# A residual stack of two LSTMs, an RNN and a mixture of experts: new start, new passage between the recurrences, later slots for the mixing

## The chip, the cores and the metric

The kernel runs on one core of one Trainium2 chip. The metric is the device time of one execution in microseconds (us); three runs of the kernel before gave 1411.74, 1411.96 and 1417.23 us, with a median of 1411.96 us.

## What is computed

`x` is [8 batches, 256 steps, 256 features]. Four layers run one after the other, each added to its input: an LSTM (L0) along the steps, a plain tanh RNN (L1) along the steps, a mixture of four experts and one shared expert (L2), and a second LSTM (L3) along the steps.

```
x = x + LSTM(x, h0 = cond)                    # z = x@Wx + b + h@Wh; 256 steps, one after the other
x = x + RNN(x, h0 = cond)                     # h = tanh(x@Wx + b + h@Wh)
gate = [mean(x), mean(head+proprio), mean(wrist+proprio)] @ gate_w + gate_b
gate = gate * (1 + scale) + shift             # scale, shift = silu(cond) @ time_w + time_b
w    = the two largest of softmax(gate), divided by their sum
x = x + sum_e w_e * mask_e * gelu(x@ew1_e + b)@ew2_e + shared expert
x = x + LSTM(x, h0 = cond)
```

The gate needs the mean over all 256 steps, so the second LSTM can't start before the first one and the RNN have ended. The expert products themselves need no gate, only `x` of their block of steps.

## The kernel before, in words

**Order.** Each engine has its own program, written out by hand in five blocks: `sync` (L433), `tensor` (L561), `scalar` (L840), `vector` (L964) and `gpsimd` (L1374). They meet by semaphores alone, and each engine takes its instructions in order. The 256 steps are eight blocks of 32; a step's number within its block is its *slot*.

**One LSTM step** is 32 products of 128x16 in half precision on TensorE (`lstm_step`, L601; weights and state are split into a high and a low part), a sum on VectorE (L1051), two tanh on ScalarE (L853, L860), and small VectorE operations that end with the low part of `h` (L1080), twice a step, once for each half of the features. Every eight slots `lay_xz` (L591) puts the input's share of the next eight steps into the accumulators of the steps. In the first recurrence the RNN follows the LSTM one step behind (`rnn_step`, L636).

**What fills TensorE.** Between the steps TensorE does large products of 128x256: in the first 63 steps the input products of the later blocks of L0 and L1, then the 1152 expert products of L2. One product is two records in the profile. A planner (L116 to L202) says how many go into each *unit* (a unit is a step, or a part of the passage): `room(u)` is 3 in the first recurrence and 4 in the second, less what else the unit does (`other_products`, L126), and `ROOM_DRAIN = 8` in the one unit between the recurrences. From step 226 (`L3_STEP + 2`) on, eight units also do `first_h`, the product of L3's `Wh` with the condition.

**The start (L444 to L457, L703 to L724, L1162 to L1190, L1374 to L1390).** SP loads `Wh` of L0 first, then the first block of `x`, eight small tables of biases, `Wx`, and the two RNN matrices. GpSimd makes the identity matrix. TensorE waits for tables and identity, transposes the tables and `x`, does the 16 input products of block 0 (32 records), the product of `Wh` with the condition (`first_h`), the RNN's products, then `lay_xz` and step 0 as an ordinary step. The largest weight, which sets the scale of the split, is found by VectorE within the partitions and by GpSimd across them (`spread_max`, L1382). VectorE splits the weights (`split_first`, L1021).

**The passage between the recurrences (L1283 to L1345, L776 to L798, L944 to L946).** VectorE ends the residual of the last block, sums it over the steps, forms the three means, TensorE multiplies them with `gate_w` and also computes `silu(cond) @ time_w`; VectorE does the softmax, a rank of the four scores in six comparisons, and the weights, one operation waiting for the other (`then`, L968). Then come seven mixing operations on whole blocks (`combine`, L409: four experts of block 0 take 2 x 4 - 1), 16 input products of L3 (32 records), their biases, the condition's share (`add_first_h`, L1036), `lay_xz`, and step 256 as an ordinary step.

**In the second recurrence** VectorE mixes block n + 1 while block n runs. One `combine` operation is done at the end of each slot from `COMBINE_SLOT` on, and TensorE begins with the input products of block n + 1 in slot 20:

```
816     lstm_step(T + s, 2, slot, wh16_3)
  ...
821     if slot == PRODUCTS_SLOT_3:                      # 20
822         pe.wait_ge(x2_op, combined_before(n + 2))    # all mixing operations of block n + 1
  ...
829     for r in rs: x_product(...)
831     expert_products(SECOND + s)
```

```
1362    lstm_step(T + s, slot, None)
1365    if 0 <= slot - COMBINE_SLOT < COMBINE_OPS[n + 1]:
1366        combine(dve, n + 1, slot - COMBINE_SLOT)
1367    if slot == HALF_BLOCK + 3: take_x3(n, 0, HALF_BLOCK)    # slot 19
```

`COMBINE_OPS` is 2 x (experts of the block) - 1. Two of the experts are masked on a third of the steps, so blocks 0, 1, 3 and 4 have four experts (7 operations) and blocks 2, 5, 6 and 7 have five (9 operations).

Of the kernel before, what the change touches and what calls it, by code (L numbers as in the profile page):

```python
# [37 lines left out]
P = 128  # L38
# [12 lines left out]
LOAD_SLOT = 7  # L51
LOAD_SHARED_SLOT = 12
COMBINE_SLOT = 10
# [3 lines left out]
ROOM_DRAIN = 8  # L57
# [6 lines left out]
def cond_residual_kernel(nc, x, cond_1024, L0_Wx, L0_Wh, L0_b, L1_Wx, L1_Wh, L1_b, gate_w, gate_b, time_w, time_b,  # L64
# [52 lines left out]
    SECOND = T + RNN_LAG  # L117
# [56 lines left out]
    def act_filled(n, fill):  # L174
        return 1 + 3 * (n - 1) + fill // 2 + 1

    def dve_filled(n, fill):
        return FILLS + 2 * (n - 1) + fill // 2 + 1
# [48 lines left out]
    with ExitStack() as ctx:  # L227
# [20 lines left out]
        half_b = sb("half_b", [P, HALVES * GATES])  # L248
# [10 lines left out]
        w_top = sb("w_top", [P, 3])  # L259
# [23 lines left out]
        first_h3 = sb("first_h3", [P, GATES * COLS])  # L283
# [9 lines left out]
        sums = sb("sums", [P, 3, HALVES, B])  # L293
        gate_in = sb("gate_in", [P, 3, HALVES, B])
# [24 lines left out]
        bulk = [psum("bulk0"), psum("bulk1")]  # L319
        early_banks = [bulk[0], bulk[1], down_ps, up_ps[1]]  # L320
        assert len(early_banks) == EARLY_BANKS

        def early_bank(n, fill):
# [3 lines left out]

        xz_dram = nc.dram_tensor("x_products", [BLOCKS, P, EARLY_FILLS, BANK], F32, kind="Internal").ap()
# [7 lines left out]
        consts, pool_c = sem("consts"), sem("pool_consts")  # L336
        vec_ps, vec_ready = sem("vec_ps"), sem("vec_ready")

        w_max_ready, w_top_ready, high_ready, wh_split, w1_split, wh3_split = (
            sem(n) for n in ("w_max_ready", "w_top_ready", "high_ready", "wh_split", "w1_split", "wh3_split"))  # L340
# [3 lines left out]
        h0_z, h0_added = sem("h0_z"), sem("h0_added")  # L344
# [16 lines left out]
        g_dve, g_act, g_pe, g_chain, g_shifted = (  # L361
            sem(n) for n in ("gate_dve", "gate_act", "gate_pe", "gate_chain", "gate_shifted"))
        wb_ready = sem("wb_ready")

        y_loaded = [sem(f"y_loaded{e}") for e in range(NE)]
        x2_op = sem("x2_op")
# [25 lines left out]

        def rnn_z_of(slot):
# [10 lines left out]
        COMBINE_OPS = [2 * len(ACTIVE[n]) - 1 for n in range(BLOCKS)]  # L404
# [29 lines left out]
        def _(sp):  # L434
# [9 lines left out]
            sp.dma_start(wh[:], L0_Wh.rearrange("(k p) n -> p k n", p=P)).then_inc(wh_in, 16)  # L444
            load_x(0)
            for name, src in (("eb1", eb1.rearrange("e (j p) -> (e j) p", p=P)),
                              ("sb1", sb1.rearrange("(j p) -> j p", p=P)),
                              ("eb2", eb2.rearrange("e (j p) -> (e j) p", p=P)),
                              ("sb2", sb2.rearrange("(j p) -> j p", p=P)),
                              ("L0_b", L0_b.rearrange("(j p) -> j p", p=P)),  # L450
                              ("L3_b", L3_b.rearrange("(j p) -> j p", p=P)),
                              ("L1_b", L1_b.rearrange("(j p) -> j p", p=P)),
                              ("cond", cond_1024.rearrange("b (j p) -> (b j) p", p=P))):
                sp.dma_start(rows[ROWS[name]:ROWS[name] + src.shape[0], :], src).then_inc(rows_in, 16)
# [36 lines left out]
            def load_xz(n):  # L491
# [4 lines left out]
                sp.wait_ge(z_ready, HALVES * BLOCK * (n - 1))  # L496
# [6 lines left out]
            for s in range(T):  # L503
# [11 lines left out]
                if s == T - 4:  # L515
                    sp.wait_ge(wh3_split, 1)
                    sp.wait_ge(h0_z, 2)
# [4 lines left out]
            def load_weighted(n):  # L522

                if n > 0:
                    sp.wait_ge(x2_op, combined_before(n))
                else:

                    sp.wait_ge(z_ready, HALVES * T)
# [14 lines left out]

            load_weighted(0)
# [871 lines left out]
```

## Time and profile before

| | us |
|---|---|
| median of three runs | 1411.96 |
| the profiled execution, its own time | 1417.43 |
| its span, first to last instruction | 1415.7 |
| TensorE busy (share of the span) | 1308.6 (92%) |
| VectorE busy | 1139.9 (81%) |
| ScalarE busy | 616.8 (44%) |
| GpSimd busy | 1.9 (0%) |
| mean granted TensorE clock | 0.933 of full speed |

The profile lists busy time by engine, the stretches of the span, the chain of waits, and groups of instructions by line. Matmuls overlap, so their durations add up to more than the time that they take; the spacing of their starts is what counts. A clock of 1.00 is 2.4 GHz, 0.50 is 1.2 GHz. The clock column reads 1.00 before its first record, at about 20 us, whatever the clock was.

### The profile page before, as it was taken

Reading aid. Unit: us, or ns where it says so; the run is one execution under the profiler, and the core shown is the slowest. Engines: PE = TensorE matmul, PEld = TensorE weight load, DVE = VectorE, ACT = ScalarE, POOL = GpSimd, SP = SyncE. Lnnn points to the kernel's source line nnn. Section 1 sums busy time; section 2 is a strip of 40 time slices with the busy share of each in tenths; the row PEclk is TensorE's granted clock in tenths of the full one; section 3 lists DMA queues with packets and bytes.
Section 4 is the critical chain, followed back from the end, with each engine's and each line's share of the span. In section 5 each row is a group of like instructions: output and inputs, shape, how many; then the busy total and the mean of one; then the engine's idle time right before and its main releaser. Section 6 shows DMA issues by size and latency. Waiting matters only on the chain.

```text
span 1415.7 us, 60184 instructions
## 1 busy us (share of the span) xinstructions
PE 1308.6 (92%) x23831; PEld 1155.2 (82%) x23831; DVE 1139.9 (81%) x8294; ACT 616.8 (44%) x2723; POOL 1.9 (0%) x10
## 2 busy tenths in 40 slices
PE   6999999999999999999969999999999999986543
PEld 5788889889889888988858888888888888875443
DVE  4898888888888788887858878888787888878875
ACT  0344444444444445443414444444544444443332
POOL 0000000000000000000000000000000000000000
PEclk8899999999999999987989999999999999996555
DMA  2545120010101001100110010010101001010000
GB/s 91 166 152 165 70 86 17 18 48 11 47 11 48 11 10 55 40 11 2 41 60 17 10 62 10 29 35 10 55 10 47 25 15 57 10 62 3 9 3 9
DMA packets 30326, 57.91 MB, mean 41 GB/s; under 512 B 3336, under 2 KB 13148, under 8 KB 29276
## 3 DMA queue, kind: packets, MB, share of 16 engines
q1 hardware_dynamic: 30044, 54.07, 11.4%
q8 instruction: 186, 3.05, 0.9%
q14 instruction: 96, 0.79, 0.2%
HBM read 34.67 MB, written 19.40 MB: 38 GB/s over the span
## 4 chain that ended last, share of the span: by engine, by line
PE 85%; DVE 9%; ACT 3%; issue 2%; POOL 0%; DVEq 0%; POOLq 0%
PE z_half L564 32%; PE up L564 19%; PE down L564 19%; PE bulk L564 7%; PE z_rnn L564 7%; DVE zs L1051 1%; ACT cell L853 1%; DVE h_seq L1075 1%; ACT tanh_c L860 1%; DVE prod L1057 1%; DVE o_scaled L1068 1%; DVE h L1080 1%; DVE cell L1063 1%; DVE h L1076 1%; DVE rnn_h L426 0%
## 5 line engine op out<-in xcount | busy, mean ns | idle before, releaser
L564 PEld LDWEIGHTS z_half<-h,wh 128*128 128x128 f16 x16384 | 483.2, 97 | 159.1 <-DVE h L1080 96.1
L564 PE MATMUL z_half<-h,wh 128*128 128x16 f16 x16384 | 495.5, 170 | 69.8 <-DVE h L1080 67.6
L853 ACT ACTIVATE cell<-zs 128x32 f32<-128x32 f32 x1024 | 219.1, 230 | 589.1 <-DVE zs L1051 589.1
L1051 DVE TENSOR_REDUCE zs<-z_half 128x32 f32<-128x64 f32 x1024 | 216.1, 225 | 166.9 <-PE z_half L564 163.2
L564 PE MATMUL up<-x,up_w 128*128 128x256 f32 x1152 | 312.1, 393 | 0.0
L564 PE MATMUL down<-hid,down_w 128*128 128x256 f32 x1152 | 312.1, 394 | 0.0
L860 ACT ACTIVATE tanh_c<-cell 128x8 f32<-128x8 f32 x1024 | 214.9, 210 | 164.9 <-DVE cell L1063 125.5
L564 PEld LDWEIGHTS up<-x,up_w 128*128 128x128 f32 x1152 | 206.1, 191 | 21.1
L564 PEld LDWEIGHTS down<-hid,down_w 128*128 128x128 f32 x1152 | 206.0, 191 | 21.0
L1057 DVE SCALAR_TENSOR_TENSOR prod<-cell 128x16 f32<-128x16 f32 x1024 | 176.0, 172 | 50.8 <-ACT cell L853 3.8
L1080 DVE TENSOR_TENSOR h<-h_seq,h 128x8 f16<-128x8 f32 x1024 | 170.6, 167 | 10.0 <-issue 0.2
L1063 DVE SCALAR_TENSOR_TENSOR cell<-prod 128x8 f32<-128x8 f32 x1024 | 170.7, 167 | 8.8
L1075 DVE TENSOR_TENSOR h_seq<-o_scaled,tanh_c 128x8 f32<-128x8 f32 x1024 | 171.4, 167 | 2.4 <-issue 1.7
L1068 DVE TENSOR_SCALAR o_scaled<-cell 128x8 f32<-128x8 f32 x1024 | 169.3, 165 | 0.2
L1076 DVE TENSOR_TENSOR h<-o_scaled,tanh_c 128x8 f16<-128x8 f32 x1024 | 163.6, 160 | 1.2 <-issue 1.1
L564 PE MATMUL bulk<-x,wx 128*128 128x256 f32 x400 | 116.0, 422 | 6.9 <-DVE x L424 5.7
L888 ACT ACTIVATE hid<-up,vec 128x256 f32<-128x256 f32 x288 | 118.5, 462 | 0.0
L564 PE MATMUL z_rnn<-h,w 128*128 128x16 f16 x2048 | 88.8, 170 | 1.1 <-DVE h L1080 1.1
L564 PE MATMUL z_rnn<-rnn_h,w 128*128 128x16 f16 x2040 | 88.3, 169 | 0.0
L564 PEld LDWEIGHTS bulk<-x,wx 128*128 128x128 f32 x400 | 75.4, 205 | 15.6 <-issue 7.3
L564 PE MATMUL z_half<-xz,ident_z 128*128 128x256 f32 x256 | 73.1, 412 | 3.1 <-DVE zs L1051 1.7
L564 PEld LDWEIGHTS z_rnn<-h,w 128*128 128x128 f16 x2048 | 72.4, 96 | 1.9 <-issue 1.5
(147 smaller groups left out, 688.5 us busy)
## 6 DMA issues: line engine op xcount, KB each, us to landing
expert_out<-y SPq DMA_DIRECT2D x36, 256.0 KB, 2.0
x_products<-y SPq DMA_DIRECT2D x30, 256.0 KB, 2.5
wh<-expert_out SPq DMA_DIRECT2D x28, 256.0 KB, 5.7
xz<-x_products SPq DMA_DIRECT2D x6, 1024.0 KB, 4.9
up_w<-in_L_cond_ew_dram SPq DMA_DIRECT2D x4, 1024.0 KB, 8.6
down_w<-in_L_cond_ew_dram SPq DMA_DIRECT2D x4, 1024.0 KB, 9.0
x_rows<-in_x_dram SPq DMA_DIRECT2D x16, 128.0 KB
wx<-in_L_cond_Wx_dram SPq DMA_DIRECT2D x2, 1024.0 KB, 6.2
```

The costliest lines, as they stand in the source:

```text
L564: return nc.tensor.matmul(out_ap, lhsT, rhs, start=start, stop=stop, skip_group_check=True)
L853: nc.scalar.activation(cell[:, m, 1:1 + GATES].rearrange("p g b -> p (g b)"), zs[:, m].rearrange("p g b -> p (g b)"), ACT.Tanh, scale=gate ...
L860: nc.scalar.activation(tanh_c[:, m], cell[:, m, 0], ACT.Tanh, scale=0.5).then_inc(cell_tanh, 1)
L888: last = nc.scalar.activation(hid[:, q % 4, j * TOK:(j + 1) * TOK], up_ps[q % 2][:, j * TOK:(j + 1) * TOK], ACT.Gelu_apprx_tanh, bias=bias)
L1051: nc.vector.reduce_sum(zs[:, m], z_of(slot, m).rearrange("p g a b -> p g b a"), AX_X).then_inc(zs_ready, 1)
L1057: nc.vector.scalar_tensor_tensor(prod[:, m], cell[:, m, 2:4], 1.0, cell[:, m, 0:2], ALU.add, ALU.mult).then_inc(prod_ready, 1)
L1063: nc.vector.scalar_tensor_tensor(cell[:, m, 0], prod[:, m, 0], 0.5, prod[:, m, 1], ALU.mult, ALU.add).then_inc(cell_ready, 1)
L1068: nc.vector.tensor_scalar(o_scaled[:, m], cell[:, m, GATES], 1.0, H_SCALE / 2, ALU.add, ALU.mult).then_inc(o_ready, 1)
L1075: nc.vector.tensor_tensor(h_seq[:, slot, m], o_scaled[:, m], tanh_c[:, m], ALU.mult).then_inc(h_parts, 1)
L1076: nc.vector.tensor_tensor(h16[:, m, 0], o_scaled[:, m], tanh_c[:, m], ALU.mult).then_inc(h_parts, 1)
L1080: nc.vector.tensor_tensor(h16[:, m, 1], h_seq[:, slot, m], h16[:, m, 0], ALU.subtract).then_inc(h_ready, 1)
```

## The change

- **Start.** Step 0 of each recurrence has no products: `h` is zero, so ScalarE takes the gates straight from `xz` (`first_gates`). The identity comes from a row of zeros with a one, written to DRAM and read back with another stride, on ScalarE's queue; so do the eight tables. SP loads `x` first, then `Wh` in two halves. `first_h_product` puts the condition's share into the four accumulators before the input products, which add to it; the maximum across partitions is found by a transposition, a reduction on VectorE and a product with ones (`max_row`, `max_spread`) instead of on GpSimd. ScalarE does the high part of the weights' split. `WARM_PRODUCTS` is 0: the loop over it does nothing.
- **First recurrence.** `silu(cond)`, its product, the four combinations of `gate_w` and the constants of the ranking are made in steps 70 to 78; most sums over the last block in steps 244 to 254. `other_products` takes 3 instead of 2 in the eight units of `first_h3`.
- **Passage.** `SECOND = T + 3` units, with `MIDDLE_ROOMS = (0, 0, 0)`. The gate is summed by TensorE from the ready sums and the last two steps; the ranking is two comparisons of 8x16; the mixing of block 0 is done for each half of the features, so that the input products of the first half start before the second half is mixed; the shared expert is added while the gate is found. The condition's share is laid into the accumulators beforehand.
- **Second recurrence.** `LOAD_SLOT` goes from 7 to 10, `LOAD_SHARED_SLOT` from 12 to 16, `COMBINE_SLOT` from 10 to 12. `PRODUCTS_SLOT_3` stays at 20.

```
-LOAD_SLOT = 7
-LOAD_SHARED_SLOT = 12
-COMBINE_SLOT = 10
+LOAD_SLOT = 10
+LOAD_SHARED_SLOT = 16
+COMBINE_SLOT = 12
-ROOM_DRAIN = 8
+MIDDLE_ROOMS = (0, 0, 0)
+WARM_PRODUCTS = 0
...
-    SECOND = T + RNN_LAG
+    SECOND = T + len(MIDDLE_ROOMS)
...
-            return 2 * (slot % LAID == LAID - 1) + (slot % LAID == RNN_LAG) + 2 * (first_h3_at(u) is not None)
+            return 2 * (slot % LAID == LAID - 1) + (slot % LAID == RNN_LAG) + 3 * (first_h3_at(u) is not None)
...
-        if u == DRAIN:
-            return ROOM_DRAIN
+        if DRAIN <= u < SECOND:
+            return MIDDLE_ROOMS[u - DRAIN]
...
-        COMBINE_OPS = [2 * len(ACTIVE[n]) - 1 for n in range(BLOCKS)]
+        COMBINE_OPS = [0] + [2 * len(ACTIVE[n]) - 1 for n in range(1, BLOCKS)]
...
-            sp.dma_start(wh[:], L0_Wh.rearrange("(k p) n -> p k n", p=P)).then_inc(wh_in, 16)
             load_x(0)
...
+            sp.dma_start(wh[:, 0], L0_Wh[0:P]).then_inc(wh_first_in, 16)
+            sp.dma_start(wh[:, 1], L0_Wh[P:D]).then_inc(wh_in, 16)
             sp.dma_start(wx[:], L0_Wx.rearrange("(k p) n -> p k n", p=P)).then_inc(wx_in, 16)
...
+            pe.wait_ge(consts, 1)
+            for n in range(WARM_PRODUCTS):
+                mm(up_ps[1][:, 0:P], ones[:], ones[:], True, True)
+
             pe.wait_ge(rows_in, 16 * 8)
-            pe.wait_ge(consts, 2)
+            pe.wait_ge(ident_in, 16)
             nc.tensor.transpose(up_ps[0][:, 0:NROWS], rows[0:NROWS, :], ident[0:NROWS, 0:NROWS]).then_inc(vec_ps, 1)
-            transposes(0, bulk[0])
-
+            transposes(0, up_ps[1])
+            pe.wait_ge(vec_ready, 1)
+            pe.wait_ge(wh_first_in, 16)
+            pe.wait_ge(wh_in, 16)
+            first_h_product(0)
+            first_h_product(1)
+            max_row(0)
+            first_h_product(2)
+            first_h_product(3)
+            max_spread(0)
             pe.wait_ge(wx_in, 16)
...
+                if fill == 0:
+                    max_row(1)
+                if fill == 1:
+                    max_spread(1)
...
-                if lstm:
-                    lstm_step(s, 1, slot, wh16)
+                if 0 < s < T:
+                    lstm_step(s, slot, wh16)
...
+            logits = z1[0:B, 0:E]
+            pe.wait_ge(rnn_zs_ready, T)
...
+            expert_products(T)
+            pe.wait_ge(rnn_tanh, T)
...
+            pe.wait_ge(spread_ready, 1)
+            mm(z1[:, 2 * P:2 * P + E * B], ones[0:B, :], spread[:].rearrange("p e b -> p (e b)"), True,
+               True).then_inc(wb_ps, 1)
...
+            for k in range(HALVES):
+                pe.wait_ge(x2_first, k + 1)
+                for fill in range(FILLS):
+                    for j in range(2):
+                        c = gate_column(2 * (fill % 2) + j, fill // 2)
+                        last = mm(tb(start_banks[fill][:, j * TOK:(j + 1) * TOK]), wx[:, k, c:c + P], x2[:, 0, :, k, :],
+                                  False, k == 1)
...
+            pe.wait_ge(mid_act, 2)
+            pe.wait_ge(mid_dve, 2)
+            lay_xz(0, 0, 1, z_before(T))
...
-                lstm_step(T + s, 2, slot, wh16_3)
-                if slot == 0:
+                if s > 0:
+                    lstm_step(T + s, slot, wh16_3)
+                if slot == 0 and n > 0:
...
+            act.wait_ge(seed_ready, 1)
+            act.dma_start(ident_dram, seed[:]).then_inc(seed_out, 16)
...
+                act.dma_start(rows[ROWS[name]:ROWS[name] + src.shape[0], :], src).then_inc(rows_in, 16)
+                if name == "L3_b":
+
+                    act.wait_ge(seed_out, 16)
+                    act.dma_start(ident[:], ident_dram.rearrange("p n -> (p n)")[0:P * P].rearrange("(p n) -> p n", p=P)
+                                  ).then_inc(ident_in, 16)
...
             def lstm_step(step, slot, rnn):
 
-                z_sum(step, slot, 0)
-                z_sum(step, slot, 1)
+                if step not in (0, T):
+                    z_sum(step, slot, 0)
+                    z_sum(step, slot, 1)
```

## Rows read from the trace of the kernel before

**Rows 1.** Head of the page.

```profile
span 1415.7 us, 60184 instructions
```

**Rows 2.** Columns: stretch in us, L1080 busy (count), clock, DMA share, GB/s.

```profile
100.00:600.00 500.00, 64.30 (x386) 1.00 0.14 47
...
740.00:1264.00 524.00, 66.63 (x400) 1.00 0.09 30
...
1314.00:1410.00 96.00, 11.99 (x72) 0.50 0.02 5
...
628.90:641.20 12.30, 1.33 (x8) 0.50 0.06 23
...
651.20:655.20 4.00, 0.33 (x2) 0.53 0.01 4
```

**Rows 3.** Timeline of TensorE at the start: start us, us, instruction.

```profile
12.13 0.38 PE L705 MATMUL up<-ident,rows 84*128 84x84 f32 x1 [12.13 <-POOL ident L1379]
...
14.56 9.88 PE L564 MATMUL bulk<-x,wx 128*128 128x256 f32 x32 [1.20 <-DVE x L1124]
...
24.28 4.41 PE L564 MATMUL down<-vec,wh 128*128 128x8 f32 x32
...
28.54 2.05 PE L564 MATMUL up<-x,w 128*128 128x256 f32 x4
...
33.66 2.05 PE L564 MATMUL z_half<-xz,ident_z 128*128 128x256 f32 x4
...
38.05 0.31 PE L564 MATMUL z_half<-h,wh 128*128 128x16 f16 x6 [0.65 <-DVE h L1080]
```

**Rows 4.** Input products from 14.5 to 19.8, then 20.2 to 24.2 us: min/median/max ns.

```profile
L564 PE MATMUL bulk<-x,wx x12: 634/634/766, 14.6 to 19.4; 128*128 128x256 f32 x12
...
L564 PE MATMUL bulk<-x,wx x20: 379/379/527, 19.8 to 24.1; 128*128 128x256 f32 x20
```

**Rows 5.** DMA issues by line: KB each, us to landing.

```profile
w<-in_L_cond_Wh_dram SPq DMA_DIRECT2D x1, 256.0 KB, 7.9
```

**Rows 6.** Timeline of VectorE in the passage.

```profile
707.86 0.17 DVE L1080 TENSOR_TENSOR h<-h_seq,h 128x8 f16<-128x8 f32 x1
...
709.76 0.59 DVE L1249 TENSOR_REDUCE sum_parts<-x 128x16 f32<-128x256 f32 x1
...
713.76 0.15 DVE L1305 COPY gs<-bulk 8x8 f32<-8x8 f32 x1 [1.06 <-PE bulk L564]
...
719.24 0.19 DVE L1333 COPY wb<-bulk 128x32 f32<-128x32 f32 x1 [0.72 <-PE bulk L564]
...
734.62 0.88 DVE L1132 TENSOR_SCALAR xz<-bulk,vec 128x256 f32<-128x256 f32 x2 [0.85 <-PE bulk L564]
```

**Rows 7.** Timeline of TensorE in the passage.

```profile
724.87 9.71 PE L564 MATMUL bulk<-x,wx 128*128 128x256 f32 x32 [5.67 <-DVE x L424]
...
736.00 1.10 PE L564 MATMUL z_half<-xz,ident_z 128*128 128x256 f32 x4 [1.41 <-issue]
...
739.55 0.95 PE L564 MATMUL z_half<-h,wh 128*128 128x16 f16 x32
```

**Rows 8.** The passage: PE, PEld, DVE, ACT, POOL busy (count), clock, DMA, GB/s.

```profile
716.40:724.80 8.40, 0.63 (x2) 0.49 (x2) 6.84 (x18) 0.25 (x2) 0.00 (x0) 0.50 0.00 0
...
724.80:730.00 5.20, 5.13 (x12) 4.17 (x13) 0.88 (x2) 0.00 (x0) 0.00 (x0) 0.50 0.47 151
```

**Rows 9.** Timeline of VectorE, block 1 of the second recurrence, slots 18 to 20.

```profile
870.52 0.69 DVE L424 TENSOR_TENSOR x<-x,w 128x512 f32<-128x512 f32 x1
...
873.14 0.67 DVE L1354 SCALAR_TENSOR_TENSOR rnn_xz<-h_seq,x 128x128 f32<-128x128 f32 x2
...
875.67 0.17 DVE L1080 TENSOR_TENSOR h<-h_seq,h 128x8 f16<-128x8 f32 x1
```

**Rows 10.** Timeline of TensorE, the same stretch, slots 20 and 21.

```profile
873.80 1.11 PE L564 MATMUL bulk<-x,wx 128*128 128x256 f32 x4
...
875.62 0.95 PE L564 MATMUL z_half<-h,wh 128*128 128x16 f16 x32
```

More of the change, by code:

```diff
@@ L579, in transposes, with x_product @@
                 last.then_inc(xT_ps, 1)
-            def x_product(bank, fill, r, rhs, done):
+            def x_product(bank, fill, r, rhs, done, first=True):
                 j, k = r // HALVES, r % HALVES
@@ new lines, in _ @@
+            for slot in (BLOCK - 2, BLOCK - 1):
+                for k in range(HALVES):
+                    mm(logits, h_seq[:, slot, k], span_w[:, 3, k], False, False)
+            expert_products(T)
+            pe.wait_ge(rnn_tanh, T)
+            for slot in (BLOCK - 2, BLOCK - 1):
+                for k in range(HALVES):
+                    last = mm(logits, rnn_h[:, (BLOCKS - 1) % 2, slot, k], span_w[:, 2, k], False,
+                              slot == BLOCK - 1 and k == 1)
+            last.then_inc(logits_ps, 1)
@@ L989, in find_power @@
                 dve.wait_ge(w_top_ready, n + 1)
[L990 removed]
+                done = chain(nc.vector.tensor_scalar(w_pow[:, one], top_banks[n][:, P:P + 1], W_LEAST, None, ALU.max))
                 dve.wait_ge(scale_chain, done)
@@ L1182, in _ @@
-            take_fill(0, 3, 0)
-            take_fill(0, 3, 1)
-            split_first()
-            dve.wait_ge(h0_z, 1)
-            dve.wait_ge(dve_fill, FILLS)
-            add_first_h(down_ps[:, 0:GATES * COLS])
-            start_lstm()
-            dve.wait_ge(scale_chain, done)
-            split_low(up_scale[:, 1:2], w1[:], w1_16[:]).then_inc(w1_split, 1)
+            for gate in range(GATES):
+                cols = slice(gate * D, (gate + 1) * D)
+                if gate == 2:
+                    max_of_row(1)
+                dve.wait_ge(first_high, gate + 1)
+                last = split_low(gate_factor(0, gate), wh[:, :, cols], wh16[:, :, :, cols])
@@ L1192, in prepare_l3, with split_rnn_low @@
+            last.then_inc(wh_split, 1)
+            for j in range(2):
+                take_fill(0, 1, j)
+            find_scales(1, find_power(1))
+            for j in range(2):
+                take_fill(0, 3, j)
+            def split_rnn_low():
+                dve.wait_ge(first_high, GATES + 2)
+                split_low(up_scale[:, 1:2], w1[:], w1_16[:]).then_inc(w1_split, 1)
             def prepare_l3(i):
@@ L1283, in _ @@
             end_x1(BLOCKS - 1, 1)
-            sum_piece(BLOCKS - 1, 1)
-            dve.wait_ge(sum_part, sum(len(parts) for parts in SUM_PIECES))
-            then(nc.vector.reduce_sum(sums[:].rearrange("p n h b -> p n (h b)"),
-                                      sum_parts[:].rearrange("p n i c -> p n c i"), AX_X))
-            head, wrist, proprio = (sums[:, n] for n in range(3))
-            lengths = [b_ - a for a, b_ in SPANS]
-            then(nc.vector.tensor_tensor(gate_in[:, 1], head, proprio, ALU.add))
@@ L1345, in _, with then @@
-            start_lstm()
+            chained = [3]
+            def then(ins):
+                chained[0] += 1
+                ins.then_inc(g_chain, 1)
+                return chained[0]
+            logits, shifted, score, top = gs[:, 16:20], gs[:, 8:12], gs[:, 20:24], gs[:, 28:32]
+            gt, eq, count = (compared[:, i] for i in range(3))
+            rank = gs[:, 24:28]
+            of_i, of_j = (logits[:, None, :].to_broadcast([B, E, E]), logits[:, :, None].to_broadcast([B, E, E]))
@@ new lines, in _ @@
+            dve.wait_ge(g_chain, done)
+            nc.vector.tensor_scalar(shifted, logits, gs[:, 40:41], None, ALU.subtract).then_inc(g_shifted, 1)
+            dve.wait_ge(g_chain, done_eq)
+            done = then(nc.vector.tensor_tensor(eq, eq, before[:], ALU.mult))
+            dve.wait_ge(g_chain, done)
+            done = then(nc.vector.tensor_tensor(count, gt, eq, ALU.add))
+            dve.wait_ge(g_chain, done)
+            done_rank = then(nc.vector.reduce_sum(rank, count, AX_X))
+            dve.wait_ge(g_tanh, 1)
@@ L1347, in take_x3 @@
+            for fill in (1, 3):
+                dve.wait_ge(mid_ps, fill + 1)
+                for j in range(2):
+                    last = take_gate(start_banks[fill], xz[:, 0, fill], fill, j, "L3_b")
+                last.then_inc(mid_dve, 1)
+            XB = -1
             def take_x3(n, a, b_):
```

533 lines of the change are left out of this document (340 added, 193 removed).

## The prediction

> **What bounds the kernel now.** I read the head of the page, then the last VectorE operation of a step (two a step, so a count gives the length of a step), then the timelines of the start, of the passage between the recurrences and of slots 18 to 21 of a block. The span of 1415.7 us [rows 1] is 512 steps in a chain, a start and a passage. A step takes 500/193 = 2.59 us in the first recurrence and 524/200 = 2.62 in the second while TensorE has products to do, and 96/36 = 2.67 near the end without products, at half clock, with the laying-in of every eighth step in it [rows 2]. So steps hardly depend on TensorE's clock unless products stand in the way: four steps of the stretch that prepares L3 take 12.3/4 = 3.08 us and one takes 4.0, at half clock [rows 2]. Step 1 begins at 38.05 [rows 3], and the passage takes from 708.03, the last `h` [rows 6], to 739.55, the first products of step 257 [rows 7]: 31.5 us. Anything before the first step or in the passage is paid in full; so is anything that a step waits for.
>
> The profiled execution (1417.43) lies 0.39% above the median of 1411.96. I sum differences against the profiled one and apply the sum to the median. A measurement here can tell about 0.5%, or 7.1 us, from no change.
>
> **Start.** Before, TensorE waits until 12.13 for GpSimd's identity [rows 3]. That and GpSimd's maximum go. Instead the tables and the identity ride ScalarE's queue; ten issues there delay nothing, as ScalarE has no other work yet. The new gate is `Wh`, now issued behind 256 KB of `x`. No row shows that order: a transfer at the tail of this queue took 7.9 us to land [rows 5], so I put `Wh` at 9 us, between 7 and 12. Then TensorE does, in order:
> - the condition's products, 32 records: 4.41 us mostly at full clock [rows 3], so up to 8.8 at half; I take 6.8, plus 0.4 for the maximum: 16.2;
> - the 32 input records. Before they take 9.88 us [rows 3], the first 12 at 634 ns and then 20 at 379 [rows 4]: the clock rises some 5.5 us after their first one. The same now: 26.0;
> - the RNN's products, 28.54 to 33.66 at half clock [rows 3], 2.6 at full; laying-in 0.9 to the next product; transposing the next `x` 0.6: 30.1.
>
> Beside it the last biases (0.88) and step 0 without products (less than one step of 2.59) end by 29.5. So step 1 begins at 30.1 instead of 38.05: **-8.0 us**. Bounds: 0 if everything runs at half clock (13.7 for the input records, then 5.1 and 2.0), -10.5 if `Wh` lands at 7.
>
> **First recurrence.** Four reductions like L1249's 0.59 us [rows 6] and some gate operations enter VectorE, six records TensorE. A mixing operation of 0.69 us in a step [rows 9] leaves steps at 2.62, so most is hidden in VectorE's idle time; bounds 0 and 2.4, I take **+1.0**. In the L3 stretch the planner's arithmetic gives six units (226 to 230, 232) no product where they had one: 6 x (3.08 - 2.59) = -2.9, and +0.3 for the maximum now on TensorE: **-2.6**. Bounds: -4, and +3 if the longer drought costs two more steps of 4.0 instead of 2.6.
>
> **Passage**, from the last `h` at 0:
> - Gate values at VectorE: 713.76 or 5.7 before [rows 6]. Everything from the sum at 709.76 to the gate products is a chain of VectorE operations that goes, 2.9 us, and the RNN's last sums are no longer added first: 2.3.
> - Weights: 5.7 us to the end of the copy at 719.24 [rows 6], 23 dependent operations of some 0.2 and a small product. Now 13: 2.6 + 1.1 = 3.7. Done at 6.0. The expert outputs are already there: no store is pending in this part, so SP issues the loads about when the last step begins.
> - Mixing before TensorE can start: 719.24 to 724.87 = 5.6 [rows 6, 7]; now half the features, six operations of 0.43: 2.6. First product at 8.7 instead of 16.8.
> - 32 records, 9.71 us before [rows 7], half clock for the first 5.2 [rows 8]. With TensorE idle from 2 to 8.7 I expect the same. The second half is mixed by 11.3, and TensorE needs it at 12 at the earliest. 18.4; last biases 0.88 [rows 6]: 19.3.
> - Laying-in 0.9 (1.10 with its tail [rows 7]). Then, as step 256 has no products of its own, four expert products (1.75) stand in front of step 257 in TensorE's queue: 22.0.
>
> 22.0 against 31.5: **-9.5**. Bounds: -11 if the clock rises sooner, -2.6 if all of it stays at half clock. The 14 products that move into the second recurrence make it end four steps later at 2.62 instead of 2.67 or a little less: **+0.2**.
>
> **Second recurrence: a new wait.** This decides the sign. With `COMBINE_SLOT` at 12, nine mixing operations fill slots 12 to 20; before, slots 10 to 18, and the last (L424) starts at 870.52 [rows 9], 3.3 us before TensorE's slot-20 products at 873.80 [rows 10]. Now it runs at the *end* of slot 20, after that step's `h`, while TensorE waits for it in slot 20 ahead of its products. Behind that wait stand four records of input products, four of expert products, and the products of step 21; VectorE's sums and both tanh of step 21 wait for these.
> - The last `h` of slot 20 starts at 875.67 and the mixing (0.69) follows at once [rows 9], to 876.45. TensorE starts at 876.5 and needs 1.71 for eight records at full clock: step 21 starts at 878.2, not 875.62 [rows 10]: +2.6.
> - In slot 19 the eighth operation (0.69) now meets `take_x3` (0.67, at 873.14) [rows 9]. One of them just fits, two push step 20 by +0.74.
>
> 3.3 us for each of the blocks 2, 5 and 6; for block 7 there are no expert products by then, but the input products run at half clock: 3.5. Together **+13.5**; blocks of four experts end at slot 18 and pay nothing. Bounds 10.5 and 13.5. TensorE then has some 3 us without large products, and in the passage its clock is low after a gap [rows 8]. A fall costs up to (4.0 - 2.6) = 1.4 us a step for a step or two. I take half of three pauses, **+2.5**, between 0 and 10. The loads' later slots cost nothing: SP is bound to stores, not slots.
>
> **Sum**: -8.0 + 1.0 - 2.6 - 9.5 + 0.2 + 13.5 + 2.5 = -2.9; 1411.96 - 2.9 = **1409**. The forecast's own range is 1403 to 1416.
>
> **Rivals.**
> - *The wait in slot 20 costs nothing* (the mixing is done sooner than the program order says). Without 13.5 and 2.5 the sum is -18.9: 1393. For it: VectorE has some idle time each step. Against: L1366 stands behind the whole step. Chance 0.13.
> - *The clock.* Pauses of TensorE, with nothing to bridge them: the start and the passage stay at half clock, and all four pauses drop it. Start 0, passage -2.6, pauses +10: 0 + 1.0 - 2.6 - 2.6 + 0.2 + 13.5 + 10 = +19.5, 1431. It decides where the input products run: from the 13th record on at 634 ns instead of 379. For it: the start and the passage have new waits between the records. Against: both times 20 of 32 records ran at 379 [rows 4, 8]. Chance 0.11.
> - *The start gains nothing*: `Wh` lands at 12 and the products stay cold. +5.1: 1417. Chance 0.13.
>
> The Trainium skill ("TensorE: Matmul & The Clock Gate", HAM oscillation) says that a matmul engine left to wait between bursts begins each burst at half clock, and advises closing the gaps; it speaks against empty units in the passage. By that rule alone the time would be that of the second rival. The trace agrees for a burst's first 5.2 us [rows 8], which are in the sum already.
>
> **How the numbers follow.** The forecast has 0.62, of which 0.13 lies below 1404.9. Faster: 0.13 + 0.13 = 0.26. Slower: the second rival and a part of the third, 0.14. Same: 0.60. The range 1396 to 1418 holds the forecast, most of the third rival and the edge of the first; the second is left out.
>
> **What would show it.** Right: step 1's products at 30 and step 257's some 22 us after the last `h`; in blocks 1, 4, 5 and 6 of the second recurrence slot 20's input products wait for L424 and step 21 is 5.2 to 6 us long; the other blocks have no such step. Wrong: no idle time of TensorE in slot 20 (first rival); 634 ns for all 32 records (second); `Wh` as releaser at 12 us (third).

## The result and the profile after

The changed kernel takes 1422.30 us (median of 8 runs, 1420.74 to 1424.1). Beside it on the same chip the kernel before took 1414.59 (8 runs, 1411.43 to 1417.23): ratio 1.0052, 95% interval 1.0039 to 1.0065. The forecast was 1409 with a range of 1396 to 1418. So the change makes the kernel slower by about half a per cent, and the time lies above the range.

The page's head, of the profile after (to compare with [rows 1]); this execution took 1421.3 us:

```profile
span 1419.2 us, 60155 instructions
...
PE 1310.8 (92%) x23812; PEld 1158.1 (82%) x23812; DVE 1132.6 (80%) x8292; ACT 618.5 (44%) x2734; POOL 0.4 (0%) x5
```

The shares of busy time tell nothing: they are those of before. The stages do. Each ends with the last low part of `h` of a step (L1080 before, L1224 after), as in [rows 2]:

| stage | before, us | after, us | measured | predicted |
|---|---|---|---|---|
| start, to the end of step 1 | 40.92 | 36.53 | -4.4 | -8.0 |
| steps 2 to 224 | 580.26 | 582.55 | +2.3 | +1.0 |
| steps 225 to 255 (L3 stretch) | 86.85 | 85.30 | -1.6 | -2.6 |
| passage, end of step 255 to end of step 257 | 34.36 | 24.28 | -10.1 | -9.5 |
| steps 258 to 511 | 665.33 | 682.95 | +17.6 | +16.2 |
| last step to the end | 7.93 | 7.57 | -0.4 | 0 |
| sum | 1415.7 | 1419.2 | +3.5 | -2.9 |

**The start after**, TensorE's timeline (start, duration, operation, count, idle time before and its releaser), to be held against [rows 3, 4]; ahead of it the issue of the last table on ScalarE's queue and VectorE's first operation on `Wh`:

```profile
5.37 0.34 ACTq L1010 DMA_DIRECT2D rows<-in_L_cond_sb_dram  x1
...
9.08 1.22 DVE L1312 TENSOR_REDUCE w_max_of<-wh 128x1 f32<-128x1024 f32 x1 [8.05 <-DMA wh<-in_L_cond_Wh_dram]
...
12.04 0.37 PE L749 MATMUL up<-ident,rows 84*128 84x84 f32 x1 [12.04 <-DMA rows<-in_L_cond_sb_dram]
...
13.06 3.42 PE L584 MATMUL bulk<-vec,wh 128*128 128x8 f32 x16
...
16.50 3.42 PE L584 MATMUL z_half<-vec,wh 128*128 128x8 f32 x16
...
20.36 3.76 PE L584 MATMUL bulk<-x,wx 128*128 128x256 f32 x8
...
24.07 1.89 PE L584 MATMUL bulk<-x,wx 128*128 128x256 f32 x8
...
26.20 3.72 PE L584 MATMUL z_half<-x,wx 128*128 128x256 f32 x16
...
33.67 0.95 PE L584 MATMUL z_half<-h,wh 128*128 128x16 f16 x32
```

TensorE begins at 12.04, practically where it began before (12.13), but now the last of the eight tables releases it. `Wh`, which I took for the gate, was half there at 9.08, when VectorE began on its first half; the second half landed at 10.64, the identity at 10.30. From 12.04 on TensorE has no pause, and its records last twice as long until 24: eight input records take 3.76 us, the next eight 1.89. The trace's first record of a granted clock is one of full clock, at 23.97; before it the lengths of the records tell the level. Step 1 begins at 33.67.

**The passage after** (against [rows 6 to 8]); timelines of VectorE and TensorE. The last `h` of step 255 ends at 704.38:

```profile
706.74 0.15 DVE L1529 TENSOR_TENSOR gs<-z_rnn,mod 8x4 f32<-8x4 f32 x1 [0.66 <-PE z_rnn L584]
...
710.21 0.19 DVE L1573 COPY wb<-z_rnn 128x32 f32<-128x32 f32 x1
...
712.88 3.75 PE L584 MATMUL bulk<-x,wx 128*128 128x256 f32 x8 [2.71 <-DVE x L1602]
716.42 2.12 PE L584 MATMUL z_half<-x,wx 128*128 128x256 f32 x8
...
723.16 1.10 PE L584 MATMUL z_half<-xz,ident_z 128*128 128x256 f32 x4 [1.17 <-DVE xz L1277]
...
725.83 0.95 PE L584 MATMUL z_half<-h,wh 128*128 128x16 f16 x32
```

Counted from there: gate values after 2.4 us (2.3 predicted), weights copied after 6.0 (6.0), first input record after 8.5 (8.7), step 257's products after 21.4 (22.0).

**Slots 19 to 21 of block 1 in the second recurrence** (steps 307 to 309), which answer to [rows 9, 10]; VectorE's timeline, then TensorE's:

```profile
859.83 0.17 DVE L1224 TENSOR_TENSOR h<-h_seq,h 128x8 f16<-128x8 f32 x1
859.92 0.69 DVE L457 TENSOR_TENSOR x<-x,rnn_h 128x512 f32<-128x512 f32 x1
860.52 0.65 DVE L1620 SCALAR_TENSOR_TENSOR rnn_xz<-h_seq,x 128x128 f32<-128x128 f32 x2
...
862.96 0.17 DVE L1224 TENSOR_TENSOR h<-h_seq,h 128x8 f16<-128x8 f32 x1
863.04 0.69 DVE L451 TENSOR_TENSOR x<-x,w 128x512 f32<-128x512 f32 x1
...
859.72 0.95 PE L584 MATMUL z_half<-h,wh 128*128 128x16 f16 x32
863.79 2.07 PE L584 MATMUL bulk<-x,wx 128*128 128x256 f32 x4 [3.12 <-DVE x L451]
865.65 1.72 PE L584 MATMUL up<-x,up_w 128*128 128x256 f32 x4
867.21 0.95 PE L584 MATMUL z_half<-h,wh 128*128 128x16 f16 x32
```

After step 307's `h` VectorE does a mixing operation and the first half of the output sum, and step 308 ends 862.96 - 859.83 = 3.13 us later instead of 2.62. After it comes the ninth mixing operation, and TensorE, idle for 3.12 us, starts the input products at 863.79. Four input and four expert records take until 867.21, when step 309 can begin: that step is 6.92 us long. Steps 405, 437 and 469 take 6.86, 7.01 and 5.45. Those four are (6.92 + 6.86 + 7.01 + 5.45) - 4 x 2.62 = 15.8, the steps before them 4 x 0.5 = 2.0, together the stage's 17.6 within 0.2.

The granted clock there, by windows of TensorE (columns: window, its length, busy time and records, granted clock, DMA share, GB/s):

```profile
857.00:863.60 6.60, 3.67 (x73) 1.00 0.00 1
863.70:867.00 3.30, 3.21 (x8) 0.50 0.00 0
867.00:871.00 4.00, 4.00 (x76) 0.99 0.02 4
```

The eight records behind the pause run at the lower of the two levels, 0.50: 3.42 us where 1.71 were reckoned.

### The profile page after: what moved, and what is told of

It reads as the page before. It is cut to its first block, busy times and chain, and to the rows that moved or that the text cites. A ratio compares the mean times of both kernels' runs of the same rounds, so it can differ in the third digit from the quotient of the medians.

```text
span 1419.2 us, 60155 instructions
## 1 busy us (share of the span) xinstructions
PE 1310.8 (92%) x23812; PEld 1158.1 (82%) x23812; DVE 1132.6 (80%) x8292; ACT 618.5 (44%) x2734; POOL 0.4 (0%) x5
## 4 chain that ended last, share of the span: by engine, by line
PE 80%; DVE 13%; ACT 4%; issue 2%; DMA 1%; ACTq 0%; DVEq 0%
PE z_half L584 31%; PE up L584 18%; PE down L584 18%; PE bulk L584 7%; PE z_rnn L584 7%; DVE h_seq L1219 2%; ACT cell L956 2%; DVE zs L1195 2%; ACT tanh_c L963 2%; DVE prod L1201 1%; DVE o_scaled L1212 1%; DVE h L1224 1%; DVE cell L1207 1%; DVE h L1220 1%; DVE rnn_h L453 0%
## 5 line engine op out<-in xcount | busy, mean ns | idle before, releaser
L584 PEld LDWEIGHTS down<-hid,down_w 128*128 128x128 f32 x1152 | 206.2, 191 | 21.4
L1224 DVE TENSOR_TENSOR h<-h_seq,h 128x8 f16<-128x8 f32 x1024 | 170.8, 167 | 9.4 <-DVE h L1220 0.4
L584 PE MATMUL bulk<-x,wx 128*128 128x256 f32 x368 | 110.7, 430 | 15.1 <-DVE x L451 12.4
L584 PEld LDWEIGHTS bulk<-x,wx 128*128 128x128 f32 x368 | 69.3, 207 | 22.9 <-DVE x L451 12.7
```

The lines of the kernel that those rows point to most:

```text
L584: return nc.tensor.matmul(out_ap, lhsT, rhs, start=start, stop=stop, skip_group_check=True)
L1224: nc.vector.tensor_tensor(h16[:, m, 1], h_seq[:, slot, m], h16[:, m, 0], ALU.subtract).then_inc(h_ready, 1)
```

## Experiments

Theory: the late mixing makes the second recurrence longer by its wait in slot 20 and the half clock behind it, and it alone outweighs what start and passage gain; the start gains only half because the tables come late and the records run at half clock. Rivals: the mixing costs the same wherever it is done; the clock falls because of the emptier start and passage; the queue order behind the wait doesn't matter. Stage times are from each run's profile. All edits are to the changed kernel except the second.

**1. Input products one slot later**

```
-PRODUCTS_SLOT_3 = 20
+PRODUCTS_SLOT_3 = 21
```

> The changed kernel, with the L3 input products one slot later (slot 21 instead of 20), so that the last of nine mixing operations, at the end of slot 20, is over before TensorE comes to them. Theory A (the wait in slot 20): steps 309, 405, 437 and 469, which take 6.92, 6.86, 7.01 and 5.45 us in the changed kernel, fall to 2.6; the steps before them, where the mixing meets the first half of the output sum, stay at 3.1. Gain 26.2 - 10.5 = 15.8 us, 1406 to 1408. Rival B (the mixing itself is on the path, late or not): the four steps stay above 4 us and the gain is under 8 us. Rival C (the clock falls all the same, because it falls between the recurrences and in the start): single steps of 3 to 4 us turn up elsewhere in the second recurrence, gain 8 to 12 us.

1408.71 us (7 runs; ratio to before 0.9946, 0.9925 to 0.9966). Steps 258 to 511 take 669.86, 13.1 less than after. Block 1 again, VectorE then TensorE:

```profile
865.08 0.69 DVE L451 TENSOR_TENSOR x<-x,w 128x512 f32<-128x512 f32 x1
...
864.79 0.99 PE L584 MATMUL z_half<-h,wh 128*128 128x16 f16 x32 [0.28 <-DVE h L1224]
865.83 1.13 PE L584 MATMUL bulk<-x,wx 128*128 128x256 f32 x4
```

The ninth operation still comes after step 308's `h`, now beside step 309's products: TensorE's input products follow them without a wait, and step 309 is 2.56 us long. Steps 405, 437 and 469 are 2.56 too; those before them stay at 3.12 to 3.15. In block 7 a step of 4.42 turned up (step 472), and 0.15 in each of the steps 310, 406 and 438. That is theory A, some 2 us short of its gain (1406 to 1408 expected), and B falls. C has the one step 472: the products in front of it ran at half clock, which the profile shows until 1295.97; in run 7 full clock was back at 1289.04, and the same step took 2.62.

**2. The three slots alone, in the kernel before**

```
-LOAD_SLOT = 7
-LOAD_SHARED_SLOT = 12
-COMBINE_SLOT = 10
+LOAD_SLOT = 10
+LOAD_SHARED_SLOT = 16
+COMBINE_SLOT = 12
```

> The kernel before, with only the three slots of the change (loads at 10 and 16, mixing from slot 12). Theory A (the wait in slot 20 is all that makes the second recurrence longer): four steps of 6 to 7 us and four of 3.1, as in the changed kernel, together +17.6 us against the kernel before, 1432. Rival C (the idle TensorE of the start and of the passage, or the products that moved behind it, are part of the cause): less than +12 us, with the four steps near 5.2 us, that is with the products behind the wait at full clock.

1434.08 us against 1416.51 of the kernel before beside it, +17.6 (ratio 1.0122, 1.0086 to 1.0159). Steps 258 to 511 take 683.69 (665.33 before), with 3.12 and then 7.15, 6.71, 6.22 and 5.44 us in the same places; steps 310 and 438, right behind two of them, take 3.1. TensorE's timeline, same view as [rows 10]:

```profile
875.10 2.08 PE L564 MATMUL bulk<-x,wx 128*128 128x256 f32 x4 [3.11 <-DVE x L424]
876.96 1.91 PE L564 MATMUL up<-x,up_w 128*128 128x256 f32 x4
878.67 1.05 PE L564 MATMUL z_half<-h,wh 128*128 128x16 f16 x32
```

The wait of 3.1 us and the half clock come with the slots alone; the emptier start and passage have no part in them. By the same 17.6 us the change without this piece would stand at 1422.3 - 17.6 = 1404.7 us (an estimate; run 7 comes to it).

**3. Expert products ahead of the wait**

```
+                if slot == PRODUCTS_SLOT_3:
+                    expert_products(SECOND + s)
                 if not last_block:
                     if slot == PRODUCTS_SLOT_3:
                         pe.wait_ge(x2_op, combined_before(n + 2))
...
-                expert_products(SECOND + s)
+                if slot != PRODUCTS_SLOT_3:
+                    expert_products(SECOND + s)
```

> The changed kernel, with the expert products of slot 20 put ahead of the wait for the mixing in TensorE's order, so that only four input products stand behind it. Theory A (what is queued behind the wait is paid): the four steps lose the expert products, 0.9 us at full or 1.75 us at half clock in three of them, so 1417 to 1420 against 1422.3; if they also keep the clock up, the four input products run at full clock too and a step falls from 6.9 to 4.4, 1415. Rival B (the lateness of the mixing alone sets the step): no change, 1422.

1423.07 us (10 runs; 1.0044, 1.0026 to 1.0062): no change, as rival B had it, but not for its reason. TensorE's timeline:

```profile
861.33 1.11 PE L584 MATMUL up<-x,up_w 128*128 128x256 f32 x4
864.62 2.08 PE L584 MATMUL bulk<-x,wx 128*128 128x256 f32 x4 [2.18 <-DVE x L451]
866.49 1.05 PE L584 MATMUL z_half<-h,wh 128*128 128x16 f16 x32
867.39 2.05 PE L584 MATMUL bulk<-x,wx 128*128 128x256 f32 x4
869.24 1.91 PE L584 MATMUL down<-hid,down_w 128*128 128x256 f32 x4
```

Step 309 does fall, from 6.92 to 5.44, as the expert records ran in the time that was lost anyway. But a pause of 2.18 us is enough: the clock is granted at half from 864.6, and now it meets the eight records of step 309's own slot, so that step 310 takes 4.45. The two steps together: 9.89 against 9.54. A pause is paid twice, in waiting and in the records that follow, here twelve at half-clock length (2.08, 2.05 and 1.91 us for each four).

**4. Warm products in the start**

```
-WARM_PRODUCTS = 0
+WARM_PRODUCTS = 44
```

> The changed kernel with 44 products of 128 columns on TensorE between 1 us and the landing of the tables at 12 us. Theory A (in the start the records run at half clock because TensorE was idle until 12.04): condition's 32 records 6.84 to 3.5 us, the eight transpositions and the first eight input records at full clock too, step 1 begins 4 to 6 us earlier than 33.67, 1416 to 1418. Rival D (the start is set by transfers: tables, Wx, then the maximum of Wh and its split): under 1.5 us, 1421 to 1423.

1419.16 us (10 runs; 1.0023, 1.0007 to 1.0039). TensorE's timeline:

```profile
0.99 11.45 PE L584 MATMUL up<-ones 128*128 128x128 f32 x88 [0.99 <-POOL ones L1642]
...
12.86 1.95 PE L584 MATMUL bulk<-vec,wh 128*128 128x8 f32 x16
...
14.77 1.85 PE L584 MATMUL z_half<-vec,wh 128*128 128x8 f32 x16
...
16.86 3.16 PE L584 MATMUL bulk<-x,wx 128*128 128x256 f32 x8
...
30.09 0.95 PE L584 MATMUL z_half<-h,wh 128*128 128x16 f16 x32
```

The condition's records take 1.95 and 1.85 us instead of 3.42 each, the input records begin at 16.86 instead of 20.36, and step 1 at 30.09, 3.6 earlier. It stays a little below the 4 expected, and the time above the 1416 to 1418, since the granted clock fell again for 3.4 us at 17.5, in the first input records, though TensorE had had no pause since 0.99. So the half clock was a real part of the start, some 3.6 us of it between these two executions.

**5. Expert tables on GpSimd's queue**

```
-                              ("eb1", eb1.rearrange("e (j p) -> (e j) p", p=P)),
...
-            pe.wait_ge(rows_in, 16 * 8)
+            pe.wait_ge(rows_in, 16 * 4)
+            pe.wait_ge(more_rows_in, 16 * 4)
...
+                pool.dma_start(rows[ROWS[name]:ROWS[name] + src.shape[0], :], src).then_inc(more_rows_in, 16)
```

`eb1`, `sb1`, `eb2` and `sb2` leave ScalarE's list and make up GpSimd's.

> The changed kernel, with the four expert tables on GpSimd's queue, which is idle, so that ScalarE's last table is issued at about 3.7 us instead of 5.4. Theory A (the start waits for the tables, which land late because they are issued last): the transposition, at 12.04 us in the changed kernel, starts when the identity is there, which was issued at 2.93 and took 7.4, so at 10.3 to 10.6, and step 1 ends 1.4 to 1.7 us earlier than 36.5. Rival D (small tables land late whatever queue they are on, as they share it with 2.5 MB of weights): transposition at 11.7 to 12.3, no gain. If GpSimd's queue is slower, it comes later than 12.3.

1421.15 us (8 runs; 1.0036, 1.0019 to 1.0054); step 1 ends at 36.58 (36.53 after). TensorE's timeline:

```profile
10.94 0.37 PE L751 MATMUL up<-ident,rows 84*128 84x84 f32 x1 [10.94 <-DMA ident<-ident_rows]
...
19.26 3.78 PE L585 MATMUL bulk<-x,wx 128*128 128x256 f32 x8
...
23.05 2.96 PE L585 MATMUL bulk<-x,wx 128*128 128x256 f32 x8
```

The tables were the gate: without the four that came last, TensorE starts 1.1 us earlier, and now the identity releases it. The end of step 1 doesn't show it: the second eight input records still took 2.96 us, as full clock is recorded only from 25.2 on. But that moment differs between executions of one start. In the seven profiles with the start of the changed kernel (its own and those of runs 1, 3 and 6 to 9) TensorE began at 11.75 to 12.04, full clock is recorded from 23.4 to 26.2 on, and step 1 began at 33.38 to 34.77; run 5's 33.72 lies among them. So what the earlier gate is worth can't be told from this run.

**6. Expert products in the passage**

```
-MIDDLE_ROOMS = (0, 0, 0)
+MIDDLE_ROOMS = (0, 4, 8)
```

> The changed kernel, with 4 and 8 expert products in the second and third empty unit of the passage. Theory A (TensorE's idle time, 706.6 to 712.9 us, keeps the first input records at half clock): the clock stays up or rises before 716.9, the 32 input records take 7.6 to 8.5 us instead of 9.9; against it 0.5 to 0.7 us by which the products delay the weights and the first record. Passage 24.3 us to 22.5 to 24.0. Rival B (what is saved is given back in front of the weights): passage 24.3 to 26. In both, twelve products fewer remain at the end, -0.2 us.

1431.87 us (2 runs; 1.0115, 1.0076 to 1.0154). The passage grows from 24.28 to 34.03. SyncE's load in the changed kernel, then SyncE's queue and VectorE in this run:

```profile
702.29 0.32 SPq L552 DMA_DIRECT2D w<-expert_out  x1
...
713.84 0.32 SPq L487 DMA_DIRECT2D expert_out<-y  x1
714.26 0.38 SPq L552 DMA_DIRECT2D w<-expert_out  x1
...
717.01 0.69 DVE L1569 TENSOR_TENSOR x<-w,x 128x512 f32<-128x512 f32 x1 [7.87 <-DMA w<-expert_out]
```

The products finish an expert, whose output is stored; SyncE takes its program in order, and the loads for block 0's mixing stand behind that store. In the changed kernel they are issued at 702.29. VectorE's wait of 7.87 us is most of the 9.75. Worse than rival B, and by a mechanism that none of the theories named: the empty units of the passage also keep stores out of the loads' way.

**7. The first half of the output sum in slot 21, on top of run 1**

```
-                if slot == HALF_BLOCK + 3:
+                if slot == HALF_BLOCK + 5:
                     take_x3(n, 0, HALF_BLOCK)
```

> The kernel with the products from slot 21 (1408.7 us), and besides the first half of the output sum in slot 21 instead of 19, after the last mixing operation. Theory A (in slot 19 two operations of 0.7 us push step 20): the four steps of 3.12 to 3.15 fall to 2.6 and none of 3.1 takes their place, -2.1 us, 1406 to 1407. Rival B (a step of 2.6 holds the second operation nowhere, it pushes slot 21 as well): no change, 1408 to 1409.

1404.55 us (4 runs; 0.9918, 0.9889 to 0.9947). The four steps of 3.12 fall to 2.55 to 2.62 and no others take their place; steps 258 to 511 take 665.91, so the whole of the 17.6 us but 0.6 is back. Theory A, though not all of the gain is its: the stage is 3.95 shorter than in run 1 where 2.1 were expected, and 1.8 of that is step 472, which full clock reached in time here.

**8. The L3 stretch with products**

```
-            ... + 3 * (first_h3_at(u) is not None)
+            ... + 2 * (first_h3_at(u) is not None)
```

> The changed kernel, with the planner counting the L3 condition product of a unit as two again, so that the units of the L3 stretch have an expert product as before. Theory A (the empty units gain what the products in the way cost): the stretch from step 225 to 255 is 1.5 us longer, 86.8 instead of 85.3, as in the kernel before. Rival E (the empty units let the clock fall as much as they save): no difference, 85.0 to 85.6.

1426.30 us (3 runs; 1.0071, 1.0044 to 1.0099). Steps 225 to 255 take 88.20 instead of 85.30: the emptied units are worth 2.9 us, twice what theory A had, rival E falls, and what the change adds to this stretch costs 88.20 - 86.85 = 1.35. In the profile of run 2, whose program is that of before in this stretch, it took 85.70 instead of 86.85, so both figures hold to about 1 us.

**9. Fewer products in the passage, loads ahead of the stores**

```
-MIDDLE_ROOMS = (0, 0, 0)
+MIDDLE_ROOMS = (0, 4, 4)
...
-            for s in range(DRAIN, SECOND):
-                store_experts(s)
...
             load_weighted(0)
+            for s in range(DRAIN, SECOND):
+                store_experts(s)
```

> The changed kernel with 4 expert products each in the second and third empty unit of the passage, and with SyncE issuing the loads for block 0's mixing ahead of the passage's stores. With 4 and 8 products and the loads behind the store the passage grew from 24.3 to 34.0 us: VectorE waited 7.9 us for the expert output, whose load stood behind the store of an output that ScalarE had only just written. Theory A (the loads' place behind a store made those 10 us, and TensorE's idle time costs the half clock of the first records): passage 22.5 to 24.0, with all 32 input records at full clock in about 7.6 us instead of 9.9. Rival F (the loads wait for more than that store): passage still above 28. Rival B (the products delay the weights by what the clock gives): 24 to 25.

1420.69 us (8 runs; 1.0043, 1.0025 to 1.0061). The passage takes 23.52. TensorE's timeline, the first and the last of four such rows:

```profile
713.55 1.97 PE L583 MATMUL bulk<-x,wx 128*128 128x256 f32 x8 [0.79 <-DVE x L1601]
...
718.80 1.89 PE L583 MATMUL z_half<-x,wx 128*128 128x256 f32 x8
```

All 32 input records run at full clock, in 713.55 to 720.69 = 7.1 us. In the changed kernel they take 9.1, from 712.88 to 721.99 (9.9 in the expectation was too much). They begin 0.7 us later. As theory A had it, TensorE's empty time in the passage costs 2.0 us of half clock, of which 0.8 are left as a gain (in nine executions with the passage of the changed kernel it took 24.09 to 24.82).

The order of loads and stores is not tested by this run, though it was meant to be. With eight products in place of twelve no expert is finished in the passage, so the moved lines issue no store; the first store is issued at 723.61, behind the mixing and the input products. That the store made the 10 us of run 6 rests on the rows of run 6, and on the wait being gone here together with the store.

**10 to 12. What the parts give together.** Run 10 is run 7 with the 44 warm products; run 11 adds the tables of run 5, with 38 warm products; run 12 is run 10 with the passage of run 9 and

```
+        if u == SECOND:
+            return 0
```

in `room`, so that no expert products stand ahead of step 257.

> Products from slot 21, the first half of the output sum in slot 21 (1404.55 us by themselves) and the 44 warm products of the start (3.6 us by themselves in the time of step 1). The parts lie in stretches that don't overlap, so they add up: 1400 to 1402. If the clock gained in the start is given back by a fall soon after, 1403 to 1405.

1399.45 us (6 runs, 1399.36 to 1403.61; ratio to before 0.9897, 0.9874 to 0.9919). Stages: 32.71 to the end of step 1, 667.17, 24.28, 665.60. The parts add up, within 1.5 us (1404.55 - 3.6 = 1401, an estimate).

> As the kernel before, with the expert tables on GpSimd's queue too and 38 warm products. On their own the tables brought the transposition from 12.04 to 10.94 us, but the clock rose later (25.2 us instead of 24.0) and step 1 ended no earlier. Theory A (the 1.1 us were lost to the clock alone): with the clock up from the warm products, step 1 ends 1.0 to 1.5 us earlier than with them alone (32.95 us): 1399 to 1401. Rival D (another transfer, the second half of Wh or Wx, takes over as the gate): no difference from it, 1400 to 1402.

1400.69 us (6 runs; 0.9894, 0.9873 to 0.9915). The transposition started at 11.77, as the warm products lasted until then, and the clock was at half from 15.9 to 22.7; step 1 ended at 34.02. No gain, but whether another transfer would have been the gate stays open, as the warm products came first.

> The fastest kernel so far (products and first half of the output sum in slot 21, warm products; 1399.45 us) with the passage of the run where 4 and 4 expert products fill it and the loads go ahead of the stores (23.5 us instead of 24.3), and besides no expert products in step 256's unit, so that none stand in TensorE's queue ahead of step 257. Theory A (those products delay step 257: its products began 1.2 us after the h they need): passage 23.5 - 1.2 = 22.3 us, in all 1397 to 1398. Rival B (the step before its tanh or VectorE's sums is what step 257 waits for): passage 23.3 to 23.7, 1398.5 to 1400.

1400.21 us (6 runs, 1397.8 to 1403.72; 0.9888, 0.9866 to 0.9909). The passage takes 21.93, 1.6 less than in run 9:

```profile
723.52 0.99 PE L585 MATMUL z_half<-h,wh 128*128 128x16 f16 x32
```

These products of step 257 start as the `h` that they need ends, at 723.46; in the changed kernel they start at 725.83 and that `h` ends at 724.35, so the expert products in front cost 1.4 us. Theory A for the passage. The time is no better than run 10's: in the profiled execution the start ended at 35.78 (clock at half from 16.8 to 23.6), 3.1 later than there, and step 472 took 4.43. Runs 10 and 12 can't be told apart, and both beat both kernels.

## Why the prediction was wrong

Between the forecast (1409.06 before rounding) and the result lie 13.2 us. The sum of the stages missed by 6.8 of them (+3.9 instead of -2.9 between the two profiled executions), the base to which I added it by the rest. Either alone would have left the time below 1418.

**Second recurrence: right in place, kind and sign.** The wait for the last mixing operation in blocks 1, 4, 5 and 6, nothing in the others; 17.6 us against 13.5 + 0.2 + 2.5. The collision in slot 19 cost 0.50 a block, not 0.74. The wait cost the predicted 2.6: after step 308's products at 859.72, a step of 3.12 would have brought step 309's at 862.84; at full clock they would have come at 863.79 + 1.71 = 865.5. What was too small is the clock: I took half of three pauses at up to 1.4 us a step; all three fell, each with 3.4 us at 0.50, and cost 3.42 - 1.71 = 1.7 us. The first rival (the wait costs nothing) falls with runs 1 and 2. In block 7 the clock was at half already; its step of 5.45 is the predicted 2.8 over 2.62.

**The step that failed: the start's gate.** "The new gate is `Wh`", put at 9 us, and "ten issues there delay nothing, as ScalarE has no other work yet". I costed the issues of the tables and not their landing: the last is issued by 5.7 and is there at 12.04. That is +3.0 of the 3.6 us missed. Nor were the others there at 9: without the tables the identity (10.30) and `Wh` (10.64) would have held TensorE, so at most some 1.7 us were the tables' own (an estimate). The transpositions ahead of the condition's products, which I left out, are 1.0 (12.04 to 13.06), and the records behind gave back 0.5. Run 5 shows the tables as the gate (without four of them TensorE started 1.1 us earlier), but not what an earlier gate is worth; run 4 shows the clock's share, 3.6 us. The start's bounds were summed wrongly too: from its own terms they are +1.0 (9 + 8.8 + 0.4 + 13.7 + 5.1 + 2.0 = 39.0) and -10.0, not 0 and -10.5. The Trainium skill says ("DMA: Bandwidth & Descriptors", Queues, rings and completion order) that SyncE's and ScalarE's queues each have a ring on the same 16 engines, which serve them in turn. The trace fits that: the last table, 1 KB, landed 6.6 us after its issue at 5.37, beside the 2.8 MB of SyncE's queue. But the identity's 64 KB stood ahead of it on its own queue as well, and no run separates the two.

**The step that was mis-sized: the first recurrence.** I expected -1.6 and it was +0.7. Run 8 gives the 2.9 us that I had for the emptied units; the additions in that stretch cost 1.35, not 0.3 (both to about 1 us). The gate operations and the records in steps 2 to 224 cost 2.3, at the upper bound of 2.4, where I chose 1.0. A little of it stands in the gate's own steps (step 73 takes 2.99); of the rest, single steps of 2.9 spread over the blocks, no run isolated the cause.

**Passage: right.** 24.28 against a predicted 34.36 - 9.5 = 24.9, and within 0.8 us at each point. That the loads were issued in time because no store was pending was worth some 8 to 10 us, as run 6 shows by putting one there. The four expert products ahead of step 257 cost 1.4, near the 1.75 that I took (run 12).

**The base.** I applied the sum to 1411.96, the median of three runs. In the five comparisons the median of the kernel before was 1414.6 to 1416.5 with 8 to 22 runs, so 2.6 us of the distance and more are there. The profiled execution of before was 2.8 above its median and the one of after 1.0 below its own; that is the other 3.8 us between the +3.9 of the profiles and the +7.7 of the medians. Part of it can be placed: in the profile of run 2, with the program of before up to step 257, the L3 stretch took 85.70 and the passage 33.29 (86.85 and 34.36 before); in both the half clock lasted 3.4 us less. Held against those, the change gains 0.4 in the L3 stretch and 9.0 in the passage, not 1.6 and 10.1.

**The second rival** (all pauses drop the clock, start and passage stay cold, 1431) was half right: all pauses did drop it. But start and passage did not stay cold: in both the last 23 to 24 of the 32 input records ran at full clock (in the start of runs 1, 7 and 8 only the last 15). The Trainium skill ("TensorE: Matmul & The Clock Gate", HAM oscillation) says that bursts with waits between them each begin at half clock, and to close the gaps. Run 9 agrees: with the gap filled, all 32 records behind it run at full clock. Run 4 agrees in part: the condition's records do, but the clock fell at 17.5 behind no gap. In the passage the filling is worth 0.8 us net, as the filling is itself in the way.

**The third rival** (the start gains nothing, `Wh` at 12) had the right time for the gate, but for another transfer, and the start did gain: 4.4 us here, 3.3 to 4.7 over the seven profiles.

## What to carry to other kernels

When a producer is moved later, hold the end of its last operation in the longest case against the start of its first consumer on the in-order engine behind it: two slots cost nothing in blocks of seven operations and 3.3 to 4.9 us in blocks of nine, and moving the consumer by one slot took most of it back. Count a wait on TensorE twice, as time and as the half clock of the records behind it. For a load, the landing behind all other traffic counts and not its issue; and ask of every load what store stands before it on its queue.

## What the hardware showed that was not expected

- In the start TensorE worked without a pause from 12.04, and its records kept the length of half clock until 24.0, through 32 records of 8 columns and eight of 256. In six more executions of the same start full clock came at 23.4 to 26.2; what decides between them is not shown.
- A pause of 2.2 us (run 3) was enough for the clock to fall in an engine that had been at full clock for over 100 us; it stayed at 0.50 for 6.8 us. After one of 3.1 us it stayed there for 3.4 us in each of three blocks of the changed kernel.
- The same start, with the same warm products, had the clock at full in run 10 from the first record of a granted clock until step 1 had ended, and at half for 3.4 to 6.8 us in runs 4 and 12, where it fell at 17.5 and 16.8 with no pause of TensorE before: 3 us between executions of one start.
